# Second attention of a fused layer: one balanced stream of fill, late norms, and paired values' products in two column groups

## The diff under test

The fill of all heads becomes one queue, taken `LEAD2` = 8 units ahead, spent at 136/40 units per tile with its debt carried on; the last two norms of a head and its `nend` stand inside the next head's first query projection. The values' products of query blocks 1 to 3 are issued two at a time: even key tiles into the output's partitions 0 to 63, odd ones into 64 to 127, with 64 columns of weights each; those of block 0 are 64 columns wide too, one at a time. At a block's end both halves of the denominator are added (a copy on ScalarE, a sum on VectorE), and both halves of the numerator are scaled and added. There are 8 buffers for exponentials, not 5.

```diff
+        queue = self.fill_second()
+        while ended[0] < 0:
+            pump(1, self.before2)
+        pump(LEAD2, self.before2)
...
-                if t == 0 and qb == 0:
-                    pump(1e9, pre)
-                    if h + 1 < H:
-                        queue += self.fill_second(h + 1)
+                while ended[0] < h:
+                    pump(1, pre)
...
-            pump(138 / 40 * 0.5, mid)
+            pump(136 / 40 * 0.5, mid)
...
+        for h in range(H):
+            for w in ("q2", "k2"):
+                for tb in range(NTB):
+                    for j in range(NJ):
+                        out.append(((w, h, tb), j, 1.0))
+                        first = w == "q2" and tb == 0
+                        if first and j in (1, 6) and pend or not first and j == 8 and len(pend) > 1:
+                            out.append((pend.pop(0), 0, 1.0))
+                            if first and j == 6:
+                                out.append((("nend", h - 1), 0, 0.0))
+                    pend.append(("nm", h, (0 if w == "q2" else 4) + tb))
...
-            return VP[:, o:o + 128]
+            return VP[:, o:o + 64]
...
+        def split(qb):
+            return qb > 0
...
-                sv, first, last = plan.bank["sv2", h, qb], t == 0, t == 4 * qb + 3
+                sv, half = plan.bank["sv2", h, qb], 64 * (t % 2) if split(qb) else 0
...
+                first, last = (t < 2, t >= 4 * qb + 2) if split(qb) else (t == 0, t == 3)
+                e.matmul(ps[sv][half:half + 64, o:512], vslice(t, h), PT[i % NPT][:, o:512], start=first,
                          stop=last).then_inc(S["sv2"], 1)
+            def soft_pair(i):
+                h, qb, t = tiles[i]
+                if not split(qb):
+                    soft_sv(i)
+                elif t % 2:
+                    soft_sv(i - 1)
+                    soft_sv(i)
...
+            def soft_den(h, qb, i):
+                e.activation(out=ARM2[0:16, :], in_=ps[sv][32:48, :], func=AF.Copy).then_inc(S["rec2"], 1)
...
+            def soft_den(h, qb):
+                e.tensor_tensor(out=ARM2[0:16, :], in0=p[96:112, :], in1=ARM2[0:16, :],
+                                op=ALU.add).then_inc(S["den2"], 1)
...
+                for half in (0, 64) if split(qb) else (0,):
+                    e.tensor_tensor(out=TMP[0:16, :], in0=p[half:half + 16, :], in1=ARM2[0:16, :],
+                                    op=ALU.mult).then_inc(S["mod"], 1)
                     e.tensor_tensor(out=MOD[0:16, blk(qb)], in0=MOD[0:16, blk(qb)], in1=TMP[0:16, :],
                                     op=ALU.add).then_inc(S["mod"], 1)
```

More of the change, by code:

```diff
@@ L246, in second_attention @@
         self.rest2 = [[] for _ in range(self.nt + LAG)]
-        queue = self.fill_second(0)
+        queue = self.fill_second()
+        ended, due = [-1], [0.0]
         def pump(budget, out):
-            while budget > 0 and queue:
+            due[0] += budget
+            while due[0] > 0 and queue:
                 key, j, cost = queue.pop(0)
+                due[0] -= cost
+                if key[0] == "nend":
+                    ended[0] = key[1]
                 if j == 0 and key[0] in ("q2", "k2"):
@@ L259, in pump @@
                     self.load(self.slot[key[0], key[1]], key)
-                budget -= cost
-        pump(1e9, self.before2)
+        while ended[0] < 0:
+            pump(1, self.before2)
+        pump(LEAD2, self.before2)
+        due[0] = 0.0
         self.ring = [5, 6, 7]
@@ L294, in second_attention, with fill_second @@
                     self.take(("sv2", h, qb), 2 + (h * 4 + qb) % 2)
-            pump(138 / 40 * 0.5, post)
+            pump(136 / 40 * 0.5, post)
         pump(1e9, self.steps2[-1][2])
         assert not early and not late and adds == 64 and not queue
-    def fill_second(self, h):
+    def fill_second(self):
         out, pend = [], []
[L301 to L309, removed]
+        for h in range(H):
[9 more added lines that the diff above has]
+                    pend.append(("nm", h, (0 if w == "q2" else 4) + tb))
+        return out + [(key, 0, 1.0) for key in pend] + [(("nend", H - 1), 0, 0.0)]
 def ffn_jobs():
@@ L355 @@
 QKB2 = (0, 1, 4)
+LEAD2 = 8
 SEMS = (
@@ L466, in build @@
         MOD = at("modn", 2048, F32, O_AO + 56 * KB)
-        PT = [at(f"pt{i}", 512, BF16, O_B + i * KB) for i in range(5)]
+        PT = [at(f"pt{i}", 512, BF16, o) for i, o in enumerate(
+            [O_B + i * KB for i in range(5)] + [O_B + 9 * KB, O_AO + 33 * KB + 512, O_AO + 34 * KB + 512])]
+        NPT = len(PT)
         QSQ = [at(f"qs{i}", 512, BF16, O_B + (5 + i) * KB) for i in range(2)]
@@ L513, in arm_no, with den_no @@
             return 2 * (4 * h + qb)
+        def split(qb):
+            return qb > 0
+        mod_at, rec_at = {}, {}
+        n_mod = n_rec = 0
+        for h in range(H):
+            for qb in range(NTB):
+                n_mod += (2 if h else 1) + 2 * split(qb)
+                mod_at[h, qb] = n_mod
+                n_rec += 2 + split(qb)
+                rec_at[h, qb] = n_rec
         def mod_no(h, qb):
-            n = 4 * h + qb
-            return n + 1 if h == 0 else 4 + 2 * (n - 4) + 2
+            return mod_at[h, qb]
+        def den_no(h, qb):
+            return 3 * h + qb
         NTT = NT // 128
@@ L753, in soft_sv @@
                 pe.wait_ge(S["vpe"], 16)
-                if first:
+                if t == 0:
                     bank_free(("sv2", h, qb))
-                e.matmul(ps[sv][:, o:512], vslice(t, h), PT[i % 5][:, o:512], start=first,
+                first, last = (t < 2, t >= 4 * qb + 2) if split(qb) else (t == 0, t == 3)
+                e.matmul(ps[sv][half:half + 64, o:512], vslice(t, h), PT[i % NPT][:, o:512], start=first,
                          stop=last).then_inc(S["sv2"], 1)
+            def soft_pair(i):
[5 more added lines that the diff above has]
+                    soft_sv(i)
             for key, j in plan.before2:
@@ L768, in _ @@
                 if i >= LAG:
-                    soft_sv(i - LAG)
+                    soft_pair(i - LAG)
                 for key, j in post:
@@ L991, in soft_exp @@
                         act.wait_ge(S[f"xd{n}"], count_n[n])
-                act.wait_ge(S["sv2"], i - 4)
+                act.wait_ge(S["sv2"], i - NPT + 1)
                 act.wait_ge(S["nfd"], 4 * h + 4)
                 act.wait_ge(S["qk2"], i + 1)
-                e.activation(out=PT[i % 5][:, o:512], in_=ps[QKB2[i % 3]][:, o:512], func=AF.Exp, scale=RSQ_HD,
+                e.activation(out=PT[i % NPT][:, o:512], in_=ps[QKB2[i % 3]][:, o:512], func=AF.Exp, scale=RSQ_HD,
                              bias=NEGB[:, h:h + 1]).then_inc(S["ex"], 1)
-            def soft_rec(h, qb, i):
+            def soft_den(h, qb, i):
                 sv = plan.bank["sv2", h, qb]
@@ L1001, in soft_rec @@
                 act.wait_ge(S["sv2"], i + 1)
-                if n:
-                    act.wait_ge(S["mod"], mod_no((n - 1) // 4, (n - 1) % 4))
+                act.wait_ge(S["mod"], mod_no((n - 1) // 4, (n - 1) % 4))
                 for k in range(4):
                     act.wait_ge(S[f"xd{k}"], count_n[k])
-                e.activation(out=ARM2[0:16, :], in_=ps[sv][32:48, :], func=AF.Ln).then_inc(S["rec2"], 1)
-                act.wait_ge(S["rec2"], 2 * n + 1)
+                e.activation(out=ARM2[0:16, :], in_=ps[sv][32:48, :], func=AF.Copy).then_inc(S["rec2"], 1)
+            def soft_rec(h, qb, i):
+                sv = plan.bank["sv2", h, qb]
+                n, r = 4 * h + qb, rec_at[h, qb]
+                if split(qb):
+                    act.wait_ge(S["den2"], den_no(h, qb))
+                    e.activation(out=ARM2[0:16, :], in_=ARM2[0:16, :], func=AF.Ln).then_inc(S["rec2"], 1)
+                else:
+                    act.wait_ge(S["sv2"], i + 1)
+                    if n:
+                        act.wait_ge(S["mod"], mod_no((n - 1) // 4, (n - 1) % 4))
+                    for k in range(4):
+                        act.wait_ge(S[f"xd{k}"], count_n[k])
+                    e.activation(out=ARM2[0:16, :], in_=ps[sv][32:48, :], func=AF.Ln).then_inc(S["rec2"], 1)
+                act.wait_ge(S["rec2"], r - 1)
                 e.activation(out=ARM2[0:16, :], in_=ARM2[0:16, :], func=AF.Exp, scale=-1.0).then_inc(S["rec2"], 1)
@@ L1015, in _ @@
                 ends2(mid)
[L1016 to L1019, removed]
+                if block_end(i - LAG - 1):
+                    soft_rec(*tiles[i - LAG - 1][:2], i - LAG - 1)
+                if block_end(i - LAG) and split(tiles[i - LAG][1]):
+                    soft_den(*tiles[i - LAG][:2], i - LAG)
                 ends2(post)
+            soft_rec(H - 1, NTB - 1, NTL - 1)
             act.wait_ge(S["mod"], mod_no(H - 1, 3))
@@ L1228, in ends2 @@
                         norm_end(key[1])
+            def soft_den(h, qb):
+                p = ps[plan.bank["sv2", h, qb]]
+                dve.wait_ge(S["rec2"], rec_at[h, qb] - 2)
```

(28 more changed lines are left out.)

## The program it belongs to

```python
q = (x @ Wq.T).reshape(b, s, H, HD)          # H = 16, HD = 128
k = (x @ Wk.T).reshape(b, s, H, HD)
v = (x @ Wv.T).reshape(b, s, H, HD)
scores = einsum('bqhd,bkhd->bhqk', q, k) / sqrt(HD)
scores = where(causal, scores, min)
out = einsum('bhqk,bkhd->bqhd', softmax(scores), v).reshape(b, s, d) @ Wo.T
mod = 0.1 * tanh(out @ A)                    # A: 2048 x 16
gate_pre = h @ W_in_base.T + mod * (h @ A) @ B
```

## Where the time went without the edit

| | |
|---|---|
| time, median of 3 runs | 4731.05 us |
| profiled execution, its own time | 4731.11 us |
| its span (slowest core) | 4729.5 us |
| TensorE busy | 4510.7 us (95%) |
| VectorE, ScalarE, GpSimd busy | 2328.5, 1531.4, 672.9 us |
| second attention in the trace | about 1440 to 2240 us |
| TensorE busy in 1480 to 1530 us | 46.59 of 50 us |
| TensorE busy in 2180 to 2240 us | 45.49 of 60 us |

### Its profile

The page is one execution under the profiler, slowest core; times in us unless marked ns, Lnnn a source line. Parts: engine busy times, 40 slices in busy tenths (PEclk is TensorE's granted clock), DMA queues, the critical chain, the costliest instruction groups (busy, mean ns, idle before and its releaser), DMA issues.

```text
span 4729.5 us, 69844 instructions; the slowest of 8 cores (4714.4 to 4729.5 us)
## 1 busy us (share of the span) xinstructions
PE 4510.7 (95%) x22693; PEld 2183.0 (46%) x23136; DVE 2328.5 (49%) x3720; ACT 1531.4 (32%) x2773; POOL 672.9 (14%) x1192
## 2 busy tenths in 40 slices
PE   6999999997999999898999999999999999999999
PEld 4554555553445444443444444444444444444444
DVE  5565555555333665445666315664346650266610
ACT  6555555555103665556222101221012220022200
POOL 0111111111003333333000000100000100000000
PEclk9999999998999999999999999999999999999999
DMA  6642222123343555102444565546855456654465
GB/s 185 63 82 45 36 41 41 32 37 81 100 122 90 150 150 132 34 23 46 85 88 88 121 154 111 91 85 122 183 113 92 86 94 149 142 92 88 86 145 123
DMA packets 183469, 452.61 MB, mean 96 GB/s; under 512 B 26400, under 2 KB 48032, under 8 KB 180688
## 3 DMA queue, kind: packets, MB, share of 16 engines
q0 software_dynamic: 78480, 272.73, 33.7%
q1 hardware_dynamic: 104640, 175.39, 12.3%
HBM read 645.15 MB, written 75.59 MB: 152 GB/s over the span
## 4 chain that ended last, share of the span: by engine, by line
PE 90%; DVE 3%; DMA 2%; issue 2%; ACT 1%; POOL 1%; SPq 0%; DVEq 0%; ACTq 0%; POOLq 0%
PE ps L794 33%; PE ps L859 19%; PE ps L627 8%; PE ps L731 8%; PE ps L652 5%; PE ps L635 4%; PE ps L682 2%; PE ps L662 2%; PE ps L679 2%; PE ps L742 2%; PE ps L756 2%; DMA w<-wv1t 1%; DMA xf<-xnat 1%; PE ps L727 1%; PE ps L714 1%
## 5 line engine op out<-in xcount | busy, mean ns | idle before, releaser
L859 PE MATMUL ps<-gu,r 128*128 128x512 bf16 x4013 | 880.2, 379 | 4.4
L1028 ACT ACTIVATE sn<-ps 128x512 f32<-128x512 f32 x384 | 229.3, 597 | 1498.3 <-PE ps L794 1498.3
L859 PEld LDWEIGHTS ps<-gu,r 128*128 128x128 bf16 x4096 | 400.8, 98 | 483.3
L731 PE MATMUL ps<-xn,w 128*128 128x512 bf16 x2006 | 586.4, 380 | 2.2
L627 PE MATMUL ps<-xn,w 128*128 128x512 bf16 x2001 | 558.1, 380 | 11.0 <-DVE k L1108 8.5
L930 ACT ACTIVATE z<-ps 128x512 f32<-128x512 f32 (+3 forms) x640 | 339.9, 532 | 433.2 <-PE ps L662 403.8
L995 ACT ACTIVATE pt<-ps,negb 128x512 bf16<-128x512 f32 (+3 forms) x640 | 382.4, 624 | 278.5 <-PE ps L742 273.9
L1410 DVE TENSOR_TENSOR ob<-ps,ob 128x512 f32<-128x512 f32 x128 | 88.6, 692 | 738.3 <-PE ps L859 738.3
L635 PE MATMUL ps<-w,xn 128*128 128x256 bf16 x2048 | 288.3, 278 | 26.2 <-DMA w<-wv1t 16.9
L1365 DVE TENSOR_TENSOR sn<-sn,ps 128x512 f32<-128x512 f32 x128 | 88.0, 688 | 441.8 <-PE ps L794 242.9
L627 PEld LDWEIGHTS ps<-xn,w 128*128 128x128 bf16 x2048 | 197.7, 98 | 216.2 <-issue 11.7
(11 more groups left out here) (159 smaller groups left out, 5926.5 us busy)
## 6 DMA issues: line engine op xcount, KB each, us to landing
r<-wint POOLq DMA_DIRECT2D x128, 512.0 KB, 7.0
r<-wupt POOLq DMA_DIRECT2D x128, 512.0 KB, 6.9
r<-wdnt POOLq DMA_DIRECT2D x128, 512.0 KB, 7.2
ob<-base_sp SPq DMA_DIRECT2D x128, 256.0 KB, 7.4
xf<-xnat SPq DMA_DIRECT2D x16, 1024.0 KB, 20.6
base_sp<-xt SPq DMA_DIRECT2D x64, 256.0 KB, 2.7
rx<-xt SPq DMA_DIRECT2D x64, 256.0 KB, 3.6
rb<-base_sp SPq DMA_DIRECT2D x64, 256.0 KB, 3.9
```

What stands on the lines that cost most here:

```text
L731: m = e.matmul(ps[b][:], w[:, j * 128:(j + 1) * 128], XN[j][:, blk(key[2])], start=j == 0, stop=j == NJ - 1)
L859: m = e.matmul(ps[b][:], R[n % NR][:, f * 128:(f + 1) * 128], GU[f][:, blk(i)], start=f == 0, stop=f == 31)
L1028: e.activation(out=SN[k % 2][which][:], in_=ps[bank][:], func=AF.Copy).then_inc(S["sn"], 1)
```

## Expected

The prediction took TensorE to bound the second attention, about 800 us of the span. Its terms: 4731 - 48 - 51 + 58 + 13 = 4703 us, 8 times in 10 within 4655 to 4750 us.

## On the chip

The edit cost 0.8% of the run time.

The changed kernel takes 1.008 times the time before, with a 95% interval of 1.0051 to 1.0109: some 38 us more (0.008 x 4731), where 28 us less were forecast. Its two undisturbed runs took 4766.20 and 4769.81 us; two more, at 4918.15 and 5297.06 us, in which four of the eight cores ran longer at a lower granted clock, are left out of this ratio.

The account below looks back on a forecast made before the run.

Parts of the forecast that it names:

- VectorE's three more operations per paired block are off the path: At the block ends of the second attention: VectorE's added operations were claimed not to lengthen the time, with no price.
- The new order of the stream: Where one head ends and the next begins in the second attention: 48 of 52 us of TensorE's waits go.
- The columns against the changes of the array's division: Values' products on TensorE: pairing saves 51 us; division changes cost 58 us for 288 pairs, 13 for block 0.
- The 13 us for the 64 products of block 0: First block's unpaired values' products, now 64 columns wide: changing the array's division for them adds 13 us.
- The strongest way to the other side: Values' products: column groups take turns or weights load in the open, 51 us not saved, 4754 us; no chance given.
- the four products of 32 rows: Place in the kernel before where TensorE's array division changes; its spacing gave the price, 0.20 us for both changes.

## Review

### Why the prediction was wrong

**What happened.** The kernel became 0.8% slower, some 38 us, and the main cause is VectorE's longer work at the end of each block of queries. Two column groups leave two halves of the output and of the denominators, and bringing them together takes a copy on ScalarE and three more operations of about 0.7 us on VectorE, for 48 blocks. VectorE takes its instructions in order, so the casts that empty the projections' PSUM banks wait behind them, and TensorE's norms' products wait for those banks: 44.3 us in the changed kernel, against 6.8 us for casts before. With the additional operations at the block ends left out, and TensorE's work unchanged, the ratio to the kernel before was 0.9967 and not 1.008: 53 us less. The granted clock in the second attention was the same in both. That run took the operations on both engines away at once, so how the 53 us divide between them is not shown.

**"VectorE's three more operations per paired block are off the path": this step failed.** It gave no reason and no price, and it did not name ScalarE's copy. But VectorE works in order, and in a stretch of the changed kernel's trace one block's end holds it for 5.3 us, 1.6 of them waiting for ScalarE's logarithm and exponential. The group of projections that was finished in that time is cast 3.3 us late there, and TensorE, which has three banks for projections and norms together, asks for its bank after only nine more projections and waits 0.95 us. Over the whole trace the casts begin up to 5.2 us late, where it was 3.4 us before the change. TensorE does not need a bank the whole time: with the norms' products six products later in a group, and all engines' work the same, they waited 17.5 us less for the casts, and the second attention became 9 us shorter. The 48 operations more on ScalarE and 144 on VectorE were priced at 0 and cost 53 us. The Trainium skill, "TensorEngine Tiling (Array Packing)", section "PSUM Bottleneck", says that dividing the array speeds up TensorE and not the emptying of PSUM. The trace agrees: an operation of VectorE that reads 16x512 of the values' bank took 0.68 us before the change and takes 0.68 us after it, and the second half of the output adds more of them. What cost time here was not the rate of emptying, but its order.

**The new order of the stream, forecast at 48 us less: right in its mechanism, sized too high.** With the stream alone, and the values' products as before, the ratio was 0.9925, 35 us less (0.0075 x 4731); the second attention alone was 37 us shorter, in the median of the eight cores. The squares and first exponentials no longer hold TensorE between the second head's start and the last head's. What was missed is that the late norms have a price: once a head a new group of projections waits for the cast of the group just finished, 17.0 us in 14 waits. By the order of the requests, the two norms inside that group use up the two other banks of three; that was read from the plan and the releaser, and not tried with a fourth bank.

**The columns against the changes of the array's division, forecast at 20 us more (58 + 13 - 51): borne out.** The changed kernel without the additional operations at the block ends differs from the kernel with the new stream alone by the pairs and the 64-column products on TensorE: 0.9967 against 0.9925, 20 us. The second attention alone says 21 us (800.0 - 779.2). The parts of this term are less sure than its sum. By the spacing both changes cost 0.22 us a pair and not 0.20. The 13 us for the 64 products of block 0 gave back only 7 us when those were 128 columns wide again, as TensorE then waited 7 us more for VectorE. Both products of a pair run at once, 0.41 us for two. The way in costs 0.10 us and the next product comes after 0.34 us and not 0.216, so a pair of 512 columns takes 0.44 us beside the 0.43 of two products in a row: all that is saved is paid back. The Trainium skill, "TensorEngine Tiling (Array Packing)", section "Key Properties", says that a change of the tiling mode drains TensorE; the trace agrees, with 0.10 us before the pair and again some 0.12 us behind it. For shorter pairs it is a loss, and each 64-column product that stands alone pays 0.20 us for nothing: 0.75 us against 0.55 for the same three products with it at 128 columns.

**The strongest way to the other side was not what cost the time.** It named column groups that take turns, or weights loaded in the open, with 51 us not saved. Taking turns is not seen: a pair has 0.41 us and a single 64-column product 0.40. Weights loaded in the open are seen, but once at each change: a product's weights are otherwise loaded some 0.2 us ahead of it, while those of a pair, and of the product behind it, begin to load only as that product begins. So this lies inside the 0.22 us that both changes cost, most of which the sum had from the four products of 32 rows. Whether the load or something else in the change makes the gap was not tried. What made the kernel slower was called off the path.

**The sum, by what was measured:** the stream takes off 35 us, pairs and 64-column products put on 20 us, and the longer block ends 53 us; together 38 us more. These three are steps of one chain of kernels, so they add up to the whole by the way they are taken. A way around the chain is the pairs with their longer block ends in the old stream: the ratio was 1.0209 (1.0118 to 1.0299), and TensorE waits there for squares and exponentials as before the change and for VectorE's casts as well. Its second attention is 75 us longer than before, where the chain gives 68 (21 + 47). It does not test the sum closely, as its granted clock between 1500 and 2200 us was 0.95 to 0.97 and not 1.00.

### What to carry to other kernels

Before an engine is called off the path, look at what stands behind the added work in its program order, and which buffer that work frees: here three operations of 0.7 us more per block end on an engine that is 49% busy, with one copy on ScalarE, in front of a cast that frees one of three banks, cost 53 us. Going to another division of the array and back cost the same 0.2 us here around a pair of 512 columns and around single products of 256 and 512; one pair of 512 columns only breaks even, and a single product never does. It follows from the spacing, though no run here tried it, that as many products as possible should stand between two changes. Splitting a sum over column groups also splits its reduction, and the joining belongs in the sum of the change.

### What the runs showed of the hardware

Changing between 128 and 64 columns costs what changing between 128 and 32 rows does: 0.10 us before and 0.12 behind, beside 0.09 and 0.115 in the kernel before. In both cases the weights begin to load with the product and not ahead of it (2314.13 us for the products of 32 rows in the kernel before, 1600.70 us for a pair).

In the last head, where nothing fills TensorE's waits, a wait for ScalarE grew to 8.0 us, as ScalarE waited 6.8 us for VectorE's sum of the denominators, which stood behind the preparation of the feed-forward part:

```profile
2271.64 0.63 ACT L1052 ACTIVATE armb<-armb 16x512 f32<-16x512 f32 x1 [6.80 <-DVE armb L1287]
2273.71 1.16 PE L771 MATMUL ps<-qq,kk 128*128 128x512 bf16 x2 [8.00 <-ACT pt L1034]
```

The granted clock was below full speed from 2220 us on, where TensorE was busy 8.05 and then 5.60 of 10 us (0.83 and 0.79), and then fell to its lower level, as the windows of the changed kernel show (stretch and length, busy us and instructions of PE, PEld, DVE, ACT, POOL, granted clock, DMA share, GB/s):

```profile
2240.00:2250.00 10.00, 7.10 (x19) 1.73 (x19) 8.64 (x15) 7.21 (x14) 5.15 (x10) 0.50 0.94 130
2250.00:2260.00 10.00, 6.92 (x23) 1.88 (x22) 8.25 (x16) 7.84 (x14) 2.17 (x4) 0.67 1.02 201
2260.00:2270.00 10.00, 4.97 (x16) 1.14 (x14) 9.27 (x18) 3.81 (x6) 2.10 (x3) 0.67 0.32 76
2270.00:2280.00 10.00, 6.26 (x19) 1.46 (x19) 6.74 (x12) 7.27 (x13) 1.42 (x4) 0.50 0.00 0
```

0.50 is 1.2 GHz. Before the change the lowest stretch of 10 us in its last head had 0.66. All this is small in the end: from the last projection to the feed-forward part the changed kernel takes 61.4 us and the kernel before 57.3.
